# Recommendation tower: the start of the kernel reordered (shift products, weight loads, GpSimd's clears)

## What was changed

- `shift_rows` is padded with zero rows from 39 to 117, so that each shift product takes all 117 rows of `x_rep` as its contraction. All seven are issued ahead of the first sum; `gbank` and the five banks of `pieces` receive them in turn, so the seventh goes into the first bank again.
- The loads of layer 2's raw weights (`w1_raw`, two parts) and of `shift_rows` stand behind those of layer 1's weights; each part of `w1` has its own semaphore. ScalarE and VectorE split layer 1's weights first, then each part of `w1` as it lands.
- The loads of the third layer's and the top network's weights (`load_top`) move from between tile 0's and tile 1's stores into the first round of the quad loop, behind the loads that are issued for tile 2 and `x_diag` of tile 1.
- The load of `x_rep` waits only for the store of the rows themselves (`rows_stored`); the wait for the two smaller stores comes behind it.
- GpSimd sets the ones of `x_cols` before anything else and clears `x_diag` behind tile 1's gathers (before: both behind tile 0's).

```diff
--- before.py
+++ after.py
@@ -42,7 +42,7 @@
 LAST_ROWS = (SHIFTS - REP * (PAIRK - 1)) * F
 XT_ROWS = 2 * F
 X_STEP = XT_ROWS
-X_LOADS, WIDE_STORES, DIAG_LOADS = 1, 3, BLK_B
+X_LOADS, WIDE_STORES, DIAG_LOADS = 1, 2, BLK_B
 
 PIECES = 10
 A_PIECES = [0, 2, 4, 6, 8]
@@ -151,15 +151,16 @@
         w1_raw = [(parts[i][:, 0:n, :], slice(i * PARTS * H, (i * PARTS + n) * H))
                   for i, n in ((0, PARTS), (1, F - PARTS))]
 
-        shift_rows = G[0:F].rearrange("p t f b -> p (t f b)")[:, 0:PAIRK * KPART].rearrange(
+        shift_rows = G[0:KPART].rearrange("p t f b -> p (t f b)")[:, 0:PAIRK * KPART].rearrange(
             "p (k r) -> p k r", r=KPART)
+        first_banks = pieces + [gbank]
 
         x_wide = t["x_wide"]
 
         const_loaded = sem("const_loaded")
         w0_loaded = sem("w0_loaded")
-        w1_loaded = sem("w1_loaded")
+        w1_loaded = [sem(f"w1_loaded{i}") for i in range(2)]
         top_loaded = sem("top_loaded")
         ids_loaded = sem("ids_loaded")
         first_row_loaded = sem("first_row_loaded")
@@ -176,6 +177,7 @@
         transposed = sem("transposed")
         x_cols_ready = sem("x_cols_ready")
         first_partners = sem("first_partners")
+        rows_stored = sem("rows_stored")
         wide_stored = sem("wide_stored")
         partners_loaded = [sem(f"partners_loaded{i}") for i in range(2)]
         pairs_ready = sem("pairs_ready")
@@ -229,10 +231,7 @@
         def _(sp):
             sp.dma_start(ids[:], t["ids"]).then_inc(ids_loaded, 16)
             sp.dma_start(first_row[:], t["first_row"]).then_inc(first_row_loaded, 16)
-            for part, cols in w1_raw:
-                sp.dma_start(part, t["w1"][cols, :].rearrange("(f g) m -> g f m", g=H)).then_inc(w1_loaded, 16)
             sp.dma_start(ident[:], t["ident"]).then_inc(const_loaded, 16)
-            sp.dma_start(shift_rows, t["shift_rows"]).then_inc(const_loaded, 16)
             whole = KPART * (PAIRK - 1)
             sp.dma_start(w0_raw[:, 0:PAIRK - 1, :],
                          t["w0"][0:whole, :].rearrange("(k p) m -> p k m", p=KPART)).then_inc(w0_loaded, 16)
@@ -243,6 +242,9 @@
                 "(k p) m -> p k m", p=KPART)).then_inc(w0_loaded, 16)
             sp.dma_start(w0_swapped[0:LAST_ROWS, PAIRK - 1, :], t["w0_swapped"][whole - F:, :]
                          ).then_inc(w0_loaded, 16)
+            for (part, cols), loaded in zip(w1_raw, w1_loaded):
+                sp.dma_start(part, t["w1"][cols, :].rearrange("(f g) m -> g f m", g=H)).then_inc(loaded, 16)
+            sp.dma_start(shift_rows, t["shift_rows"]).then_inc(const_loaded, 16)
 
             def store_tile(tile, i):
 
@@ -251,7 +253,7 @@
                 src = emb[i % 2]
                 sp.wait_ge(gathered[i % 2], gathers)
                 whole = bass.AP(flat.tensor, flat.offset, [[D, P], [FIELDS * COLS, GATHERS], [1, D]])
-                sp.dma_start(whole, src[:]).then_inc(wide_stored, 16)
+                sp.dma_start(whole, src[:]).then_inc(rows_stored, 16)
                 some = bass.AP(flat.tensor, flat.offset + (F + 1) * COLS, [[D, (FIELDS - 1) * TILE_B], [1, D]])
                 sp.dma_start(some, src[TILE_B:P, 0, :]).then_inc(wide_stored, 16)
                 more = bass.AP(flat.tensor, flat.offset + (F + FIELDS) * COLS, [[D, P], [FIELDS * COLS, 4], [1, D]])
@@ -259,14 +261,13 @@
 
             def load_x(tile, i):
 
-                stored = value(sp, (tile + 1) * WIDE_STORES * 16)
-                used, turned = value(sp, (tile - 1) * PAIRK), value(sp, tile - 1)
-                wait(sp, pairs_ready, used)
-                wait(sp, x_cols_ready, turned)
-                sp.wait_ge(wide_stored, stored)
+                wait(sp, pairs_ready, (tile - 1) * PAIRK)
+                wait(sp, x_cols_ready, tile - 1)
+                sp.wait_ge(rows_stored, (tile + 1) * 16)
                 first = x_wide[bass.ds(tile, 1), 0:F, :].rearrange("o r c -> (o r) c")
                 for r in range(REP):
                     sp.dma_start(x_rep[i % 2][r * F:(r + 1) * F, :], first).then_inc(x_rep_loaded[i % 2], 16)
+                sp.wait_ge(wide_stored, (tile + 1) * WIDE_STORES * 16)
 
             def load_partners(tile, i):
                 for r in range(REP):
@@ -287,13 +288,6 @@
 
             store_tile(0, 0)
             load_x(0, 0)
-            sp.dma_start(w2[:], t["w2"].rearrange("(f g) m -> g f m", g=H)).then_inc(top_loaded, 16)
-            sp.dma_start(wt1[:], t["wt1"].rearrange("(k p) n -> p k n", p=P)).then_inc(top_loaded, 16)
-            sp.dma_start(wt2[:], t["wt2"].rearrange("(k p) n -> p k n", p=P)).then_inc(top_loaded, 16)
-            sp.dma_start(wt3[:], t["wt3"]).then_inc(top_loaded, 16)
-            sp.dma_start(bt1[:], t["bt1"]).then_inc(top_loaded, 16)
-            sp.dma_start(bt2[:], t["bt2"]).then_inc(top_loaded, 16)
-            sp.dma_start(dense[:], t["dense"]).then_inc(top_loaded, 16)
             store_tile(1, 1)
             load_x(1, 1)
             sp.wait_ge(w0_lo_ready, 1)
@@ -310,6 +304,17 @@
                         load_partners(tile + 2, (i + 2) % TILES)
                     if not (last and i == TILES - 1):
                         load_diag(tile + 1, (i + 1) % TILES)
+                    if first and i == 0:
+                        load_top()
+
+            def load_top():
+                sp.dma_start(w2[:], t["w2"].rearrange("(f g) m -> g f m", g=H)).then_inc(top_loaded, 16)
+                sp.dma_start(wt1[:], t["wt1"].rearrange("(k p) n -> p k n", p=P)).then_inc(top_loaded, 16)
+                sp.dma_start(wt2[:], t["wt2"].rearrange("(k p) n -> p k n", p=P)).then_inc(top_loaded, 16)
+                sp.dma_start(wt3[:], t["wt3"]).then_inc(top_loaded, 16)
+                sp.dma_start(bt1[:], t["bt1"]).then_inc(top_loaded, 16)
+                sp.dma_start(bt2[:], t["bt2"]).then_inc(top_loaded, 16)
+                sp.dma_start(dense[:], t["dense"]).then_inc(top_loaded, 16)
 
             over_quads(sp, quad)
             sp.wait_ge(y_copied, QUADS)
@@ -322,7 +327,8 @@
             def find_rows(tile, i):
 
                 wait(pool, gathered[i % 2], value(pool, (tile - i % 2) * GATHERS * 8))
-                wait(pool, wide_stored, value(pool, (tile - 1) * WIDE_STORES * 16))
+                wait(pool, rows_stored, (tile - 1) * 16)
+                wait(pool, wide_stored, (tile - 1) * WIDE_STORES * 16)
                 pool.tensor_tensor(rows[i % 2][:], ids[:, bass.ds(tile, 1), :].rearrange("p o j -> p (o j)"),
                                    first_row[:], ALU.add).then_inc(rows_ready, 1)
                 pool.wait_ge(rows_ready, value(pool, tile + 1))
@@ -344,17 +350,16 @@
                 pool.wait_ge(tree_done, g * TREE + 2)
                 pool.tensor_tensor(out4[:], v[:, 0:4], v[:, 16:20], ALU.add).then_inc(tree_done, 1)
 
+            for i in range(TILES):
+                pool.memset(x_cols[i][:, :, F:FX], 1.0).then_inc(ones_set, 1)
             pool.wait_ge(ids_loaded, 16)
             pool.wait_ge(first_row_loaded, 16)
             for tile in range(2):
                 find_rows(tile, tile)
                 for j in range(GATHERS):
                     gather(tile, tile, j)
-                if tile == 0:
-                    for i in range(2):
-                        pool.memset(x_diag[i][:], 0.0).then_inc(diag_cleared, 1)
-                    for i in range(TILES):
-                        pool.memset(x_cols[i][:, :, F:FX], 1.0).then_inc(ones_set, 1)
+            for i in range(2):
+                pool.memset(x_diag[i][:], 0.0).then_inc(diag_cleared, 1)
             find_rows(2, 2)
             for j in range(GATHERS):
                 gather(2, 2, j)
@@ -454,20 +459,20 @@
                 act.wait_ge(y_ready, u + 1)
                 nc.scalar.activation(sum1[0:1, bass.ds(u * P, P)], xbank[0:1, 0:P], ACT.Copy).then_inc(y_copied, 1)
 
-            act.wait_ge(w1_loaded, 2 * 16)
-            for part, cols in w1_raw:
-                last = nc.scalar.activation(w1_hi[:, cols], part.rearrange("p f m -> p (f m)"), ACT.Copy)
-            last.then_inc(w1_hi_ready, 1)
             act.wait_ge(w0_summed, 1)
             nc.scalar.activation(w0_hi[:, 0:PAIRK - 1, :], w0_raw[:, 0:PAIRK - 1, :], ACT.Copy)
             nc.scalar.activation(w0_hi[0:LAST_ROWS, PAIRK - 1, :], w0_raw[0:LAST_ROWS, PAIRK - 1, :], ACT.Copy
                                  ).then_inc(w0_hi_ready, 1)
+            for (part, cols), loaded in zip(w1_raw, w1_loaded):
+                act.wait_ge(loaded, 16)
+                nc.scalar.activation(w1_hi[:, cols], part.rearrange("p f m -> p (f m)"), ACT.Copy
+                                     ).then_inc(w1_hi_ready, 1)
             act.wait_ge(ones_set, TILES)
             copy_x_cols(0, 0)
             for k in range(PAIRK):
                 take_pairs_high(0, 0, k)
             copy_cur1_hi(0, 0)
-            act.wait_ge(w1_lo_ready, 1)
+            act.wait_ge(w1_lo_ready, 2)
 
             def quad(u, first, last):
```

(31 more changed lines are left out.)

## The program it belongs to

```python
e = stack([tbl_f[ids[:, f]] for f in range(39)], axis=1)      # (1024, 39, 16)
x0, xk, outs = e, e, []
for W in (f0, f1, f2):                                        # (39*39,128), (128*39,128), (128*39,128)
    z = einsum('bfd,bgd->bfgd', x0, xk).reshape(b, f * g, d)
    cur = einsum('bpd,pm->bmd', z, W)
    outs.append(cur)
    xk = cur
z = sum(concatenate(outs, axis=1), axis=-1)                   # (1024, 384)
h = maximum(concatenate([z, dense_ctx], axis=1) @ W_top1 + b_top1, 0.0)
h = maximum(h @ W_top2 + b_top2, 0.0)
y = h @ W_top3
```

## Where the time went without the edit

| | |
|---|---|
| time, median of 3 runs | 1332.29 us (1331.56 to 1333.27) |
| the profiled execution: time / span | 1330.08 us / 1328.3 us |
| mean granted TensorE clock | 0.992 |
| TensorE busy | 1276.6 us (96% of the span) |
| VectorE busy | 1155.5 us (87%) |
| GpSimd busy | 1050.0 us (79%) |
| ScalarE busy | 915.7 us (69%) |
| DMA moved | 76.08 MB, mean 57 GB/s |

### Its profile

One profiled execution on the slowest core, in us unless ns is written; L12 is line 12 of the kernel. 1 busy time (PEld: TensorE's weight loads), 2 busy tenths in 40 slices (PEclk: granted clock), 3 DMA queues, 4 the chain that ended last, 5 costly groups with the idle time before them and its releaser, 6 DMA issues. The chain is left out here.

```text
span 1328.3 us, 21624 instructions
## 1 busy us (share of the span) xinstructions
PE 1276.6 (96%) x5983; PEld 1015.4 (76%) x5983; DVE 1155.5 (87%) x3210; ACT 915.7 (69%) x3053; POOL 1050.0 (79%) x743
## 2 busy tenths in 40 slices
PE   4799999999999999999999999999999999999998
PEld 2487777887778777887778877788777877788787
DVE  3499999699988999789996999969999799988983
ACT  2377776577766777677775777757776677767783
POOL 7588888688886888779887788968888688884661
PEclk9799999999999999999999999999999999999999
DMA  7732333322333332223333033331233322223000
GB/s 192 163 58 53 61 64 65 62 38 47 53 62 62 64 58 43 47 52 62 66 64 59 10 64 66 64 62 15 57 64 65 62 54 44 45 57 62 1 3 1
DMA packets 129421, 76.08 MB, mean 57 GB/s; under 512 B 90792, under 2 KB 98201, under 8 KB 129301
## 3 DMA queue, kind: packets, MB, share of 16 engines
q1 hardware_dynamic: 119061, 72.07, 26.6%
q0 software_dynamic: 10240, 2.64, 2.3%
HBM read 68.16 MB, written 3.87 MB: 54 GB/s over the span
## 5 line engine op out<-in xcount | busy, mean ns | idle before, releaser
L392 ACT ACTIVATE parts<-pieces,x_cols 128x128 f32<-128x128 f32 x2560 | 718.1, 377 | 166.1 <-PE pieces L688 164.0
L526 DVE SCALAR_TENSOR_TENSOR parts<-pieces,x_cols,parts 128x128 f32<-128x128 f32 x2432 | 679.4, 340 | 113.2 <-PE pieces L688 92.0
L686 PE MATMUL pieces<-w_hi,cur_hi 128*128 128x512 f32 (+1 forms) x1280 | 548.1, 428 | 22.4 <-DVE parts L526 22.2
L688 PE MATMUL pieces<-w_hi,cur_lo 128*128 128x512 f32 (+1 forms) x1280 | 498.6, 390 | 0.0
L687 PE MATMUL pieces<-w_lo,cur_hi 128*128 128x512 f32 (+1 forms) x1280 | 498.4, 389 | 0.0
L340 POOL TENSOR_TENSOR parts<-parts 128x1024 f32<-128x1024 f32 x127 | 320.3, 2522 | 140.0 <-DVE parts L526 136.8
L331 POOL DMA_INDIRECT emb<-in_table,rows x320 | 342.2, 1069 | 80.8 <-issue 62.1
L686 PEld LDWEIGHTS pieces<-w_hi,cur_hi 128*128 128x128 f32 x1280 | 241.5, 189 | 93.5 <-DVE parts L526 43.8
L411 ACT ACTIVATE pairs_hi<-pairs 117x512 fp32r<-117x512 f32 (+1 forms) x224 | 141.9, 634 | 202.2 <-DVE pairs L536 192.2
L688 PEld LDWEIGHTS pieces<-w_hi,cur_lo 128*128 128x128 f32 x1280 | 240.9, 188 | 51.5
L687 PEld LDWEIGHTS pieces<-w_lo,cur_hi 128*128 128x128 f32 x1280 | 242.0, 189 | 47.7
(11 more groups left out here) (66 smaller groups left out, 596.4 us busy)
## 6 DMA issues: line engine op xcount, KB each, us to landing
partners<-x_wide SPq DMA_DIRECT2D x62, 546.0 KB
partners<-x_wide SPq DMA_DIRECT2D x31, 468.0 KB
x_rep<-x_wide SPq DMA_DIRECT2D x96, 78.0 KB
emb<-in_table,rows POOLq DMA_INDIRECT x320
x_diag<-x_cols SPq DMA_DIRECT2D x256, 10.0 KB
x_wide<-emb SPq DMA_DIRECT2D x32, 80.0 KB
x_wide<-emb SPq DMA_DIRECT2D x32, 32.0 KB
wt<-in_wt SPq DMA_DIRECT2D x1, 1024.0 KB
```

The source lines that it names most:

```text
L392: last = nc.scalar.activation(parts[n % 2][:, 4 * i + r, :], src[:, r * H:(r + 1) * H], ACT.Copy, scale=x_cols[n // 4][:, n % 4, f:f + 1])
L526: nc.vector.scalar_tensor_tensor(acc, src[:, r * H:(r + 1) * H], x_cols[n // 4][:, n % 4, f:f + 1], acc, ALU.mult, ALU.add).then_inc(acc_d ...
L686: nc.tensor.matmul(dst[:, 0:width], hi[:, cols], w1_hi[:, ws], start=True, stop=False)
L688: nc.tensor.matmul(dst[:, 0:width], lo[:, cols], w1_hi[:, ws], start=False, stop=True).then_inc(l2d_ready if q in D_PIECES else l2a_ready, 1)
```

## Forecast, written ahead of the run

With TensorE busy for 96% of the span, only the beginning could change, bound by tile 0's pair steps and tile 1's partners. 8 us gained less 1 us cost gave 7 us: 1325 us, range 1318 to 1330.5.

## Timing with the edit

About level: a run takes 0.38% less time than it did.

The changed kernel takes 1327.25 us (median of 7, 1326.80 to 1329.13), the kernel before in the same rounds 1332.50 us (median of 7, 1331.56 to 1333.59): ratio 0.9962, 95% interval 0.9951 to 0.9974, so 3.5 to 6.5 us less. The profiled execution took 1326.90 us with a span of 1325.1 us, 3.2 us less than the profiled one of before. That one (1330.08 us) was 2.4 us quicker than the median of its kernel, which is why the two profiles lie closer together than the medians.

The account below looks back on a forecast made before the run.

Parts of the forecast that it names:

- the gate: Start of VectorE's first pairs of tile 1, set by its partners' landing: 58.5 to 50.5 us, 8 us gained.
- tile 0's own chain: Tile 0's seven pair steps, from shift products at 25.4 us to the last copy at 44.1; to end 4 us earlier.
- tile 0's last copy: Last copy into cur1_hi, ending tile 0's pair steps: forecast near 40 us instead of 44.1, 4 us earlier.
- the sum: Forecast total for the beginning: 8 us from tile 1's earlier pairs, less perhaps 1 us for moved top weights: 7 us.
- The two shift products between the sums: Last two of tile 0's seven shift products, priced at 2.05 us for two, to be made ahead.
- the 4 of the sum: Part of the 8 us gain claimed from layer 2 starting earlier: 4 us.
- The cost of the moved top weights: About 4 MB loading during tile 0's layer 2, stretching GpSimd's gathers: perhaps 1 us lost.

## Afterwards

### Why the prediction was right, and where its steps were not

**The direction, the size and the gate were right.** The prediction put tile 1's partners, not tile 0's own chain, as what sets the gain, and said 7 us less in a range of 2 to 14; measured were 5.25 us less (ratio 0.9962, 0.9951 to 0.9974). The main cause of the measured outcome is that VectorE's first pair step of tile 1 starts 6.2 us earlier, at 52.3 instead of 58.5 us, because tile 1's rows, x_rep and partners no longer stand behind 4.7 MB of top weights in the queue, and because the last of tile 1's gathers is issued at 33.6 instead of 35.9 us. Tile 1's reduction then starts 3.9 us earlier, and every later stage keeps that within a microsecond. With the top weights alone put back, the pair step was at 58.4 again and only 1.5 us of the gain were left. With only tile 1's partners loaded earlier in the kernel before (with tile 0's rows in them, at the same sizes), and nothing of the change in it, the pair step came 2 to 3 us earlier and the time fell by 3.3 us, though tile 0's last copy came 4.2 us later.

**How much each part moved the gate.** With the top weights alone moved in the kernel before, the stores of tile 1 came at 38.2 instead of 41.7 us and the last packet of its partners ended at 54.1 instead of 57.2; with the whole change the stores came at 36.05 and the last packet ended at 50.8. Of the other 2 us at the stores neither GpSimd's clears nor the order of layer 2's weights carries much alone: with either put back in the changed kernel the stores came at 36.0 and 36.9. That x_rep waits for fewer stores was not taken back alone; from the stores to the issue of the partners it was 3.7 us instead of 4.2.

**The gate was put 2 us too early.** The stores were forecast at 35 us and came at 36.05. The partners' landing was forecast at 50 to 51 us, and their last packet did end at 50.8; but the sum set this landing, 50.5, against the pair step's start of 58.5, and the start comes 1.4 to 1.6 us behind the last packet (57.2 and 58.53 before, 50.8 and 52.33 after). The load of the partners took as long as before, 12.6 us from its issue to the pair step.

**Tile 0's chain was mis-sized, and it did not matter.** The last copy was put near 40 us, 4 us earlier; it came at 42.36, 1.7 us earlier. The two shift products between the sums were priced at 2.05 us; that is one of them, and both took 4.04. With all seven ahead, the first sum had to wait for them and started at 31.95 us instead of 30.42. The clock stood at half (0.5, 1.2 GHz) from 37.8 to 44.6 us, so the last sums and the six warm-up matmuls, 2.69 instead of 1.56 us, ran at that level, and layer 2 started at 44.65 instead of 45.56. So layer 2 gave 0.9 us and not the 4 of the sum, and VectorE's idling before the pair step shrank to 3.4 us from 8.6, where about 4 were to be left. With the shift products put back to 39 rows, five ahead and two between the sums, the kernel took 1326.4 us where the one before took 1331.2 (ratio 0.9958, 0.9944 to 0.9972): the padding and the making of all products at once are worth nothing that these intervals can show.

**The cost of the moved top weights was not there.** The prediction charged 1 us for loading them beside tile 0's layer 2, where they would stretch the gathers. They load between 70 and 88 us, and the distance between the two kernels is 3.9 us at tile 1's reduction (83.5 us) and 3.9 at tile 2's (120.2). With the top weights alone moved in the kernel before, the way from the first pair step to tile 1's reduction took 29.1 us, between the 28.9 and 29.2 of the kernel before.

**What the prediction missed is a second limit right behind the first.** Between 44 and 56 us TensorE's releases of finished work can reach ScalarE and VectorE late and in a bunch. In the kernel after, ScalarE took its third piece 3.0 us and VectorE its third 5.8 us behind the last matmul, at 54.85, though it had been free since 53.0; of the 6.2 us won at the pair step 2.3 were lost before tile 1's reduction, 1.8 of them in this one wait. With the partners loaded some 15 us earlier still (tile 0's rows in them again), the kernel took 1326.0 us (ratio 0.9958, inside the changed kernel's 0.9951 to 0.9974): the late releases held the pair step at 53.4. The kernel before has them too in one of its two profiles, until 56.2 us, hidden behind a pair step that was to start at 58.5 anyway.

What brings the late releases on is not shown. With tile 2's gathers held until the first block was summed, they were gone in the one execution made, every one of the first five pieces being taken up within 0.6 us; but they are absent from the first profile of the kernel before as well, where the gathers ran. The load of the partners is not needed for them: they came with the partners there since 35 us, while DMA moved 21 to 22 GB/s.

**The clears were a part of the gain that the prediction counted only as earlier stores.** With the two clears of x_diag put back between tile 0's and tile 1's gathers, the kernel took 1330.6 us (1328.6 to 1335.2; ratio 1.0001), which is no gain, although its stores (36.0 us) and the partners' last packet (50.8) were no later. In its trace the late releases start sooner and hit tile 0's copy (5.2 us of waiting) as well as the first pieces (5.9 us). Tile 2's gathers begin at 35.1 us there and at 37.3 in the changed kernel. That the clears work by keeping these gathers further from tile 0's chain is argued, not shown.

The top weights alone were not enough either: moved in the kernel before, without the clears, they gave 0.9 us by the ratio (0.9993, 0.9984 to 1.0002), though the partners' last packet ended at 54.1 instead of 57.2 us; ScalarE's first piece was released at 55.9, and the pair step started at 59.1. The weights' order is not the second condition: with w1 loaded and split first again the kernel kept its gain (ratio 0.9965).

So the direction and the gate were foreseen, and the size in part by luck: the range of 2 to 14 us is wide, and 7 was the sum of a gate 2 us too early, a cost that was not there, and no term for the late releases, which depend on a small part of the change that was counted for something else.

What stays open is also whether the recording has a share in the delay. Of semaphore updates the first profile of before holds 20,270 records and every other trace 15,900 to 16,800, the one with the gathers held (16,454) among them, so records are missing. In the two stretches of 4 us from 44 us on the first profile of before has 131 and 60, the second, with late releases, 8 and 6, the kernel after 25 and 11, and the run with the gathers held 50 and 117. The Trainium skill (DMA: Bandwidth & Descriptors, Why a DMA increments its semaphore by 16 and not by 1) says that all 16 engines post an increment for each DMA generated by GpSimd; ten gathers a tile would be 160 updates beside those of the pieces, by estimate. The trace agrees in the number: for tile 0's ten gathers the first profile of before records 160 updates, and the second 109. It does not show that these updates hold back the others. A narrower test, the gathers spread out rather than held, was not tried.

### What to carry to other kernels

Where a wait ends in a load, look at what stands ahead of that load in its queue and move what is not needed for long behind it; but look in the same rows for what would end just behind the wait, since here a second limit 2.5 us behind the first took more than a third of the gain back at once, and the gain was gone in the median when one small part of the change was missing. Where an estimate sets a landing against a start, add what lies between the two, here 1.4 to 1.6 us. A chain that ends before the gate may be sped up without any effect: tile 0's copy came 2.2 us later in one run and 1.7 earlier in another, with the time unchanged. Where a release looks late, compare the consumer's start with the end of the last matmul, piece by piece, and take a second profile of the kernel before, as one trace can miss a state that the other has.

### What the runs showed of the hardware

- A release can be late by microseconds. In eight of eleven profiles pieces of TensorE were released 3 to 9 us behind their last matmul between 44 and 56 us, then several within 0.2 us of each other; in the second profile of before the records of five releases stand between 56.13 and 56.34 us, the first of them 7.6 us behind its matmul. They were not seen in the first profile of before, with tile 2's gathers held, and in the kernel before with its partners earlier, where the pieces started too late (52 us) to show them.
- A float32 product of 117 contraction rows takes as long as one of 39: two products took 1.95 and 1.94 us at the full clock. At the half clock one took 2.05.
- The clock of TensorE fell to half at 28.5 to 31.0 us in the five profiles with 39-row products, two of them between the sums (before 31.0 and 30.4, top weights moved 28.5, shift products put back 29.8, partners earlier in the kernel before 28.5). In the six with 117 rows and all products ahead it stood at 2.4 GHz until 37.8 us or later (37.8, 39.2, 39.2, 43.0, 52.8 and 53.9). In both the engine did shift products back to back and then sums with pauses for VectorE. Which of padding and order does it was not separated, and the time showed no effect of it.
- VectorE's split of w1 holds up GpSimd's gathers. In the kernel before one gather took 5.23 us while VectorE's L602 ran (21.88 to 27.3 us); in the kernel after, where that split comes in two parts (L608, 2.83 us at 15.49 and 2.69 at 20.41), each part held one gather, 3.48 and 3.02 us. Most others take 0.94 to 0.97 us. The timeline of the kernel before, then of the kernel after:

```profile
22.88 5.23 POOL L331 DMA_INDIRECT emb<-in_table,rows  x1 [0.30 <-issue]
```

```profile
15.66 3.48 POOL L337 DMA_INDIRECT emb<-in_table,rows  x1 [0.30 <-issue]
...
20.41 2.69 DVE L608 TENSOR_TENSOR w_lo<-parts,w_hi 128x2432 fp32r<-128x2432 f32 x1 [2.09 <-ACT w_hi L468]
...
20.91 3.02 POOL L337 DMA_INDIRECT emb<-in_table,rows  x1 [0.30 <-issue]
```

  The Trainium skill (SBUF — State Buffer, Who interferes with whom) says that an instruction of VectorE with two SBUF inputs contends with an instruction of GpSimd that reads SBUF, and infers that the generation of descriptors is not held up by it. The trace agrees with the first if the issue of a gather, which reads its indices from SBUF, counts as such a read, and not with the second: in both kernels the gather ends about 0.8 us behind VectorE's subtraction.
